# Expert tiles of a mixture-of-experts layer: TensorE's weight places loaded per tile, and column copies moved from GpSimd to VectorE

**Trace summary.** One profiled execution on the slowest core, in us unless ns is written; L12 is line 12 of the kernel. 1 busy time (PEld: TensorE's weight loads), 2 busy tenths in 40 slices (PEclk: granted clock), 3 DMA queues, 4 the chain that ended last, 5 costly groups with the idle time before them and its releaser, 6 DMA issues.

```text
span 449.4 us, 10429 instructions
## 1 busy us (share of the span) xinstructions
PE 365.7 (81%) x2750; PEld 269.6 (60%) x2751; DVE 265.0 (59%) x878; ACT 227.7 (51%) x580; POOL 237.5 (53%) x420
## 2 busy tenths in 40 slices
PE   1889899998899998869797689899999989999300
PEld 1776566665566665436575477778777877776200
DVE  3327866569877989652665424454444544453886
ACT  1133577776667675542732246566556655561100
POOL 1113124565357756877777317776768577773000
PEclk9999999999999999985888969999999999999655
DMA  8833520000012211222126734544455454502995
GB/s 264 310 134 106 173 62 20 22 23 29 13 42 74 76 59 60 89 93 79 69 104 217 234 102 139 163 150 133 134 153 160 126 155 148 161 12 72 311 340 210
DMA packets 35239, 56.44 MB, mean 126 GB/s; under 512 B 6969, under 2 KB 26240, under 8 KB 35200
## 3 DMA queue, kind: packets, MB, share of 16 engines
q1 hardware_dynamic: 28288, 38.13, 26.9%
q0 software_dynamic: 6912, 17.84, 11.0%
HBM read 32.36 MB, written 24.53 MB: 127 GB/s over the span
## 4 chain that ended last, share of the span: by engine, by line
PE 61%; DVE 12%; issue 8%; ACT 8%; POOL 5%; DMA 4%; SPq 1%; POOLq 0%; DVEq 0%; ACTq 0%
PE bank L1551 16%; PE bank L1567 8%; PE bank L1541 4%; PE bank L1257 4%; PE bank L1381 4%; PE bank L1297 3%; POOL tokens_by_expert L567 3%; ACT scratch L1117 3%; PE bank L1282 2%; DMA w_f<-results_by_token 2%; PE bank L1560 2%; DVE w_f L981 2%; PE bank L1305 2%; PE bank L1413 2%; ACT ot L1135 2%
## 5 line engine op out<-in xcount | busy, mean ns | idle before, releaser
L596 POOL DMA_INDIRECT results_by_token<-scratch,isel x80 | 78.6, 982 | 49.1 <-DVE scratch L973 27.3
L1167 ACT ACTIVATE qt<-bank,mod_cols 128x128 f32<-128x128 f32 x160 | 64.5, 454 | 52.3 <-PE bank L1541 52.1
L1551 PE MATMUL bank<-w_f,qt 128*128 x320 | 85.6, 391 | 1.2 <-ACT qt L1167 0.7
L567 POOL DMA_INDIRECT tokens_by_expert<-zrow,idx x64 | 63.6, 994 | 18.2 <-issue 16.5
L959 DVE TENSOR_TENSOR qt<-qt,bank 128x128 f32<-128x128 f32 x80 | 23.0, 288 | 78.2 <-ACT qt L1175 78.2
L1551 PEld LDWEIGHTS bank<-w_f,qt 128*128 128x128 f32 x320 | 55.9, 195 | 7.6 <-issue 2.2
L1567 PE MATMUL bank<-w_f,qt 128*128 x160 | 47.9, 382 | 0.0
L692 DVE TENSOR_REDUCE mx<-bank 128x4 f32<-128x512 f32 x64 | 39.7, 682 | 8.0 <-PE bank L1257 7.6
L535 POOL TENSOR_TENSOR qk_s<-scratch 128x320 f32<-128x320 f32 x16 | 14.4, 897 | 55.8 <-DVE scratch L875 55.7
L1541 PE MATMUL bank<-cf_s,xt 128*128 128x128 f32 x160 | 31.7, 282 | 10.1 <-issue 10.1
L508 POOL TENSOR_TENSOR pw_out<-pw_in,cf_s 128x3 f32<-128x3 f32 x21 | 18.8, 896 | 39.3 <-issue 19.0
(11 more groups left out here) (194 smaller groups left out, 739.7 us busy)
## 6 DMA issues: line engine op xcount, KB each, us to landing
xt<-tokens_by_expert SPq DMA_DIRECT2D x80, 144.0 KB, 2.2
w_f<-results_by_token SPq DMA_DIRECT2D x16, 512.0 KB, 5.3
w_f<-in_wbig SPq DMA_DIRECT2D x16, 432.0 KB, 5.2
tokens_by_expert<-zpad SPq DMA_DIRECT2D x17, 144.0 KB, 2.5
x_all<-in_x SPq DMA_DIRECT2D x16, 128.0 KB, 3.1
out<-x_all SPq DMA_DIRECT2D x16, 128.0 KB, 3.7
results_by_token<-scratch,isel POOLq DMA_INDIRECT x80
scratch<-in_wmod SPq DMA_DIRECT2D x2, 512.0 KB, 6.4
```

Source lines behind the costliest of these rows:

```text
L567: g.indirect_dma_start(out=z_dram, out_offset=bass.IndirectOffsetOnAxis(ap=idx[:, n, k:k + 1], axis=0), in_=zrow[:, n, :], in_offset=None) ...
L596: g.indirect_dma_start(out=y_dram, out_offset=bass.IndirectOffsetOnAxis(ap=isel[:, i:i + 1], axis=0), in_=fy[:, i % 4, :], in_offset=None, ...
L1167: a.activation(ht[:, i, k, :], banks[BK_FT + i][:, P * k:P * (k + 1)], ACT.Identity, bias=mod_cols[:, k:k + 1], scale=mod_cols[:, 2 + k:3 ...
L1551: last = mm(banks[BK_FG + i][:, 0:2 * F], ht[:, i, k, :], w_f[:, bass.ds(offs[0][t.d % UN] + (2 * GU + 2 * F * k), 2 * F)], start=(k == 0) ...
```

**Timings so far.**

- median of 3 runs: 452.71 us (451.43 to 452.93)
- the profiled execution's own time: 451.23 us
- its span in the trace: 449.4 us
- mean granted TensorE clock: 0.933
- busy in the span: PE, DVE, ACT, POOL: 81%, 59%, 51%, 53%
- the chain that ended last: PE, DVE, issue, ACT, POOL: 61%, 12%, 8%, 8%, 5%
- first transposes of a tile, first product after the tiles: 259.1 us, 408.2 us

**Task.**

```python
h = _layernorm(x) * (1 + ca) + sa
x = x + ga * attention(h)                       # 16 heads of 16, 4 key-value heads, window 64
h = _layernorm(x) * (1 + cb) + sb
topk_weight, topk_idx = _route(h, gate_weight, bias)        # 4 of 16 experts
weight_matrix = (one_hot(topk_idx) * topk_weight[..., None]).sum(1)   # normalised, times 2.5
g = einsum('th,nfh->ntf', h, gate_w)
u = einsum('th,nfh->ntf', h, up_w)
routed = einsum('ntf,nhf,tn->th', silu(g) * u, down_w, weight_matrix)
x = x + gb * (routed + _swiglu(h, sh_gate_w, sh_up_w, sh_down_w))
```

**Patch.** GpSimd no longer copies `wsel` and `isel`; VectorE does, at the end of each step, after loading that one tile's expert number into a register. TensorE loads the offset of the gate and up weights, and that of the down weights, for one tile at a time within the step, in place of eight of each ahead of every eighth step (and ahead of the first and of the last four).

```diff
-        def registers(engine, row, lag, t, top):
+        def registers(engine, row, lag, t, top, count=UN):
             return nc.values_load_multi_w_load_instructions(
-                reg_row[row:row + 1, lag, bass.ds(t.times(1), UN)], [engine], min_val=0, max_val=top,
+                reg_row[row:row + 1, lag, bass.ds(t.times(1), count)], [engine], min_val=0, max_val=top,
...
         GpSimd
-            pool.wait_ge(s_reg, 3)
-            experts = [None]
             def places(t, j):
-                if flive(j, 0):
-                    i = t.d % UN
-                    if i == 0:
-                        experts[0] = registers(mybir.EngineType.Pool, 3, 0, t, NE - 1)
-                    e = experts[0][i]
-                    pool.wait_ge(s_zl[i], turn(t, UN, 16, 16))
-                    if fafter(j, UN):
-                        pool.wait_ge(s_fyr, t.times(1, 1 - UN))
-                        pool.wait_ge(s_fys[i % 4], turn(t, 4, 16, -16))
-                    g.tensor_copy(wsel[:, i:i + 1], xt[:, i, bass.ds(e + D, 1)]).then_inc(s_fw, 1)
-                    g.tensor_copy(isel[:, i:i + 1], xt[:, i, bass.ds(e + (D + NE), 1)]).then_inc(s_fx, 1)
                 if flive(j, 4):
...
-            for j in range(FT + 4):
+            for j in range(4, FT + 4):
...
         VectorE
+            dve.wait_ge(s_reg, 3)
             def halves(t, j):
...
+                if flive(j, 0):
+                    i = t.d % UN
+                    e = registers(mybir.EngineType.DVE, 3, 0, t, NE - 1, 1)[0]
+                    dve.wait_ge(s_zl[i], turn(t, UN, 16, 16))
+                    if fafter(j, UN):
+                        dve.wait_ge(s_fys[i % 4], turn(t, 4, 16, -16))
+                    v.tensor_copy(wsel[:, i:i + 1], xt[:, i, bass.ds(e + D, 1)]).then_inc(s_fw, 1)
+                    v.tensor_copy(isel[:, i:i + 1], xt[:, i, bass.ds(e + (D + NE), 1)]).then_inc(s_fx, 1)
...
         TensorE
-            offs = [registers(mybir.EngineType.PE, 1, 1, Tile(0, 0), (NE - 1) * GU),
-                    registers(mybir.EngineType.PE, 2, 3, Tile(0, 0), (NE - 1) * D)]
...
             def tiles(t, j):
-                if j is None or j < FT:
-                    if t.d % UN == 0 and j != 0:
-                        offs[0] = registers(mybir.EngineType.PE, 1, 1, t, (NE - 1) * GU)
-                        offs[1] = registers(mybir.EngineType.PE, 2, 3, t, (NE - 1) * D)
-                elif j == FT:
-                    offs[0] = registers(mybir.EngineType.PE, 1, 1, t, (NE - 1) * GU)
-                    offs[1] = registers(mybir.EngineType.PE, 2, 3, t, (NE - 1) * D)
...
                 if flive(j, 1):
+                    at = registers(mybir.EngineType.PE, 1, 1, t, (NE - 1) * GU, 1)[0]
                     pe.wait_ge(s_fh0, u.times(1, 1))
...
-                                  w_f[:, bass.ds(offs[0][t.d % UN] + (2 * GU + 2 * F * k), 2 * F)], start=(k == 0), stop=(k == KD - 1))
+                                  w_f[:, bass.ds(at + (2 * GU + 2 * F * k), 2 * F)], start=(k == 0), stop=(k == KD - 1))
                     last.then_inc(s_fg, 1)
+                if flive(j, 3):
+                    to = registers(mybir.EngineType.PE, 2, 3, t, (NE - 1) * D, 1)[0]
                 if flive(j, 2):
...
-                    mm(banks[BK_FY + i][:, 0:D], fat[:, i, :], w_f[:, bass.ds(offs[1][t.d % UN] + (DOWN0 + 2 * D), D)],
+                    mm(banks[BK_FY + i][:, 0:D], fat[:, i, :], w_f[:, bass.ds(to + (DOWN0 + 2 * D), D)],
```

**After the run.** The edit cost 2.5% of the run time.

The changed kernel takes 463.85 us (461.94 to 465.07, 4 runs) beside 452.23 us of the kernel before in the same comparison: 1.0254 times as long, with a 95% interval of 1.0211 to 1.0297, so 11.6 us slower. The profiled execution has a span of 462.7 us, against 449.4 us.

The account below looks back on a forecast made before the run. The prediction took TensorE to bound the stage of expert tiles, with holes at the batches of register loads; 452.7 us less 10 us gained gave 443 us, 8 times in 10 between 437 and 455 us.

Parts of the forecast that it names:

- TensorE is the limit of the stage: Stage of expert tiles: TensorE has no idle time between batches of register loads, its tiles following every 1.63 us.
- nine holes of about 1.26 us: TensorE, at the batches of register loads: 9 holes, 11.3 us in all, of which 10 us counted as gained.
- A batch is 16 loads for 1.26 us: TensorE's register loads: one load costs about 0.08 us, so two per tile cost 0.16 us, as an estimate.
- The stream is a little ahead of the array: TensorE within a tile: its instruction stream runs ahead, so most of the added loads hide under 1.63 us of matmuls.
- VectorE has room for a load and two copies: VectorE, per tile: copies of 0.4 us at most fit narrowly into 0.75 us idle; the load can run under a 0.47 us operation.
- GpSimd's release: GpSimd loses the column copies, but was not the limit; no gain was counted for it.
- The strongest way to the other side: Loads and address arithmetic delay each of 80 tiles 0.2 us on TensorE or VectorE: about 457 us; chance of slower 0.23.

**Why the prediction was wrong.**

The main cause of the 11.6 us: in the loop, TensorE's instruction stream takes 1.87 to 1.90 us per tile with two more loads, each with an instruction that works out its address, while its array needs 1.63 us. The stream became the limit of every step. From the transposes of the loop's first tile to those of its last it is 139.9 us where it was 127.2 us, holes included: 12.7 us more. The steps ahead of it and the part behind it give about 1.3 us back (the first eight steps take 14.42 in place of 15.55 us, the part behind the last tile's transposes 6.12 in place of 6.33 us).

|---|---|---|
| load of one value (changed kernel, 128 records) | 0.30 | 0.36 |
| load of eight values (kernel before, 16 records) | 0.59 | 0.65 |
| register operations for a load's address (changed kernel) | 0.05 | 0.10 |
| instruction of waiting (changed kernel, 232 records, none over 0.051) | 0.05 | 0.11 |

So two loads of one value and their two addresses are 2 x (0.36 + 0.10) = 0.93 us of stream per tile. In these passes of the changed kernel no instruction of waiting took longer than 0.051 us, so no other engine held the stream up there; in the kernel before 56 of 232 were over 0.07 us, up to 0.44 us. Of the 1.89 us of a step some 0.96 us are left for all other instructions, as an estimate, and the sums come out: with one load and its address 1.42 us, under the array's 1.63 us, and the steps took 1.63 us; with two loads and no addresses 1.68 us, and they took 1.66 to 1.67 us.

- *TensorE is the limit of the stage, and the batches of loads leave nine holes of about 1.26 us on the path, of which 10 us in all are gained.* Right as to the path: with TensorE's loads put back in batches, and VectorE's copies kept, the holes came back and the time with them, 451.92 us (1.0022 times the kernel before). But the change does not take them away whole: the first step of each pass of the loop behind the first pass still takes 2.38 to 2.56 us, about 0.6 us more than the others. There the stream also has the loop's branch and the update of its counter.
- *A batch is 16 loads for 1.26 us, so one load costs 0.08 us, and two add 0.16 us to a tile's stream.* This is the step that failed. The batch was two load instructions of eight values each, with one instruction of address arithmetic, and the price does not go by the value: a load of eight took 0.59 us, a load of one 0.30 us. One per tile in place of one per eight makes 16 loads out of 2 in eight steps, and 15 more arithmetic instructions. What the change adds to a tile's stream measures 0.93 us, not 0.16 us.
- *The stream is a little ahead of the array, so most of it is hidden.* Right that there is room, and most of the 0.93 us is hidden: about 0.67 us (1.63 less 0.96, an estimate). The rest shows in every tile of the loop. With one load and its address per tile the steps stay at 1.63 us (449.6 us in all). With two loads from fixed places in the table (so with the weights of other experts) they take 1.66 us and the kernel 447.0 us; with the same arithmetic put back on no address, for added waits that were long met, 1.88 to 1.91 us and 462.95 us. The prediction set no time for the stream's step, and no row that it read has one.
- *VectorE has room for a load and two copies.* Right: the copies take 0.15 us each, the load hides under the operation ahead of it, and 0.7 us of idle time are left. GpSimd's release brought nothing, as forecast.
- *The strongest way to the other side: every tile 0.2 us later on TensorE, 80 tiles, 457 us.* The right mechanism, and on TensorE; it measured 0.24 to 0.27 us per tile over the 72 tiles of the loop, none in the steps written out. The time came out above 457 us because the holes came back only in part, with about 0.6 us left at the start of a pass.

The Trainium skill's page "Perfetto Trace Analysis", in "Sequencer Loop", says that an engine's sequencer pushes engine instructions into a queue and starts executing control instructions in microcode ("ucode"). The measurements fit that: the gaps are ended by "issue", they sit at whatever instruction stands behind the load (moving the load ahead of the transposes moved them there, at 463.52 us), and arithmetic that no load needs costs as much as an address. It was not tried to write the whole loop out, which would make every place in the table a constant.

**What to carry to other kernels.**

Count the instructions of a stream, and not only the values that they load: here a load of eight values took 0.59 us and a load of one 0.30 us, so eight single loads cost about four times one load of eight, and in a loop each place that depends on the counter adds an arithmetic instruction (0.10 us). Spreading a batch of control work over the steps hides it only while the whole stream of a step stays shorter than the engine's work for it; ask for that time first, and keep the work that depends on the counter few. When "issue" ends an engine's idle time in every step, take instructions out of its stream rather than move them.

**What the runs showed that was not expected.**

- The same two loads per tile cost nothing in steps written out (1.63 us per tile) and 0.25 us in the loop. There the loads alone just fill the step, and the address arithmetic comes on top: constant places bring the loop to 1.66 us.
- TensorE's stream had 0.93 us per tile more to do, and only 0.25 us of it showed.
- TensorE's busy share rose from 92.8% to 97.3% of a 100 us stretch while it did 459 matmuls in place of 501.
- A column copy of 128 x 1 takes 0.15 us on VectorE, 0.20 us on GpSimd; 160 of them off GpSimd changed the time by nothing (1.0022, 0.9989 to 1.0056).
